# A two-layer graph kernel on one core: the second layer falls behind the first in two steps, in iterations 4 to 6, instead of in one step in iterations 8 and 9

## The edit

`DEEP` becomes 4, so that the same change of order comes four graphs earlier, and it takes three iterations: iteration 4 has only the first half of `go` of graph 2 as second layer work on TensorE, iteration 5 the other half and `ag` of graph 2, iteration 6 all of graph 3 and two `u`. `BY_DMA` becomes 8 and `TILED` 3; with `TILED` also `SQUARES`, from which the second norm's variance comes from ScalarE's squares. Iterations 7 and on are `deep_iteration`, which is unchanged. The hunks stand in the order constants, GpSimd, ScalarE (its lists, then where they are called), VectorE, TensorE; VectorE and TensorE call their lists in the same way.

```diff
     DVE_LOW = 2
     STEADY = 3
 
-    DEEP = STEADY + 5
-
-    BY_DMA = DEEP + 3
-
-    TILED, TILED_END = DEEP - 2, GRAPHS - 3
+    DEEP = STEADY + 1
+
+    BY_DMA = DEEP + 4
+
+    TILED, TILED_END = DEEP - 1, GRAPHS - 3
 
     SQUARES, SQUARES_END = TILED, GRAPHS - 1
 
...
                 normalise_second(later(k, DEEP + 1, 3))
                 low_v(k)
                 add_bias(k)
-                if k == DEEP:
+                if k <= DEEP + 1:
                     low_xt(k + 2)
-                low_xt(k + 3)
+                if k > DEEP:
+                    low_xt(k + 3)
                 low_at(k - 1)
 
             gp.wait_ge(s_bk, 16)
...
                 normalise_first(k - 1)
                 high_xt(k + 2)
                 high_v(k)
-                if k < DEEP - 1:
-                    high_x1(k - 1)
-                else:
-                    store_x1(k - 1)
-
-            def first_deep_iteration(k):
+                high_x1(k - 1)
+
+            def without_second_layer(k):
                 exponentials(k)
                 high_e(k)
                 copy_xw(k)
...
                 high_u(k + 1)
                 normalise_first(k - 1)
                 store_x1(k - 1)
+                high_xt(k + 2)
                 high_v(k)
+
+            def with_late_second_layer(k):
+                exponentials(k)
+                high_g(k - 3, 0)
+                high_e(k)
+                copy_xw(k)
+                high_at(k - 2)
+                high_g(k - 3, 1)
+                score_sums(k + 1)
+                high_u(k + 1)
+                normalise_first(k - 1)
+                store_x1(k - 1)
                 high_xt(k + 2)
+                high_v(k)
                 high_xt(k + 3)
 
-            def second_deep_iteration(k):
+            def with_two_u(k):
+                high_x1(k - 3)
                 exponentials(k)
                 copy_xw(k)
                 high_at(k - 2)
                 high_e(k)
                 score_sums(k + 1)
                 high_u(k + 1)
-                high_x1(k - 3)
                 high_g(k - 3, 0)
                 high_g(k - 3, 1)
                 score_sums(k + 2)
...
             high_x1(1)
             for k in range(STEADY, DEEP):
                 iteration(k)
-            first_deep_iteration(DEEP)
-            second_deep_iteration(DEEP + 1)
-            for k in range(DEEP + 2, LAST - 1):
+            without_second_layer(DEEP)
+            with_late_second_layer(DEEP + 1)
+            with_two_u(DEEP + 2)
+            for k in range(DEEP + 3, LAST - 1):
                 deep_iteration(k)
             high_x1(LAST - 4)
             exponentials(LAST - 1)
...
                     transpose_x(k + 3)
                 transpose_x(k + 4)
 
-            def first_deep_iteration(k):
+            def without_second_layer(k):
                 degree_inverse(k - 3)
                 aggregate(k - 3)
+                low_x1(k - 2)
                 second_sum(k - 3)
                 edge_weights(k)
                 second_statistics(k - 3)
                 hops(k - 1)
                 first_sum(k - 1)
+                first_statistics(k - 1)
+                transpose_adj(k + 2)
                 low_u(k + 1)
-                first_statistics(k - 1)
                 row_inverse(k)
                 inner_hop(k)
+                transpose_x(k + 4)
+
+            def with_late_second_layer(k):
+                edge_weights(k)
+                low_g(k - 3, 0)
+                hops(k - 1)
+                first_sum(k - 1)
+                first_statistics(k - 1)
                 transpose_adj(k + 2)
+                low_g(k - 3, 1)
+                low_u(k + 1)
+                row_inverse(k)
+                inner_hop(k)
                 transpose_x(k + 4)
 
-            def second_deep_iteration(k):
+            def with_two_u(k):
+                transpose_x1(k - 3)
+                degree_inverse(k - 4)
+                aggregate(k - 4)
+                low_x1(k - 3)
+                second_sum(k - 4)
                 edge_weights(k)
+                second_statistics(k - 4)
                 hops(k - 1)
                 first_sum(k - 1)
                 first_statistics(k - 1)
                 low_u(k + 1)
-                transpose_x1(k - 3)
-                low_x1(k - 3)
+                low_g(k - 3, 0)
                 transpose_adj(k + 2)
-                low_g(k - 3, 0)
-                transpose_x(k + 4)
                 low_g(k - 3, 1)
                 low_u(k + 2)
                 row_inverse(k)
                 inner_hop(k)
+                transpose_x(k + 4)
 
             def deep_iteration(k):
                 transpose_x1(k - 3)
...
                 eu_product(k)
                 broadcast_si(k + 1)
                 ag_product(k - 2)
-                if k < DEEP - 1:
-                    transpose_x1(k - 1)
-
-            def first_deep_iteration(k):
+                transpose_x1(k - 1)
+
+            def without_second_layer(k):
                 vh_product(k)
                 ev_product(k - 1)
                 u_product(k + 1)
                 eu_product(k)
                 broadcast_si(k + 1)
-
-            def second_deep_iteration(k):
+                go_product(k - 2, 0)
+
+            def with_late_second_layer(k):
+                vh_product(k)
+                ev_product(k - 1)
+                go_product(k - 3, 1)
+                u_product(k + 1)
+                eu_product(k)
+                broadcast_si(k + 1)
+                ag_product(k - 3)
+
+            def with_two_u(k):
                 vh_product(k)
                 ev_product(k - 1)
                 u_product(k + 1)
```

More of the change, by code:

```diff
@@ L1375, in _ @@
                 iteration(k)
-            first_deep_iteration(DEEP)
-            second_deep_iteration(DEEP + 1)
-            for k in range(DEEP + 2, LAST):
+            without_second_layer(DEEP)
+            with_late_second_layer(DEEP + 1)
+            with_two_u(DEEP + 2)
+            for k in range(DEEP + 3, LAST):
                 deep_iteration(k)
```

## The computation

```python
def layer0(X, A):                       # graph attention, then K = 3 hops
    Xw = X @ Wv + bv
    sj, si = Xw @ aw[:d, 0], Xw @ aw[d:, 0]
    e = leaky_relu(sj[:, None, :] + si[:, :, None] + ab[0], 0.2)
    alpha = A * exp(e)
    T = alpha / (sum(alpha, -1, keepdims=True) + 1e-12)
    H, Xk = 0, X
    for k in range(3):
        H = H + Xk @ Wk[k] + bk[k]
        Xk = T @ Xk
    return relu(H)

def layer1(x, adj, W):                  # W is 256 x 512
    agg = (adj @ x) / maximum(sum(adj, -1, keepdims=True), 1e-6)
    return relu(concatenate([x, agg], 2) @ W.T)

x = layernorm(x + layer0(x, adj))
x = layernorm(x + layer1(x, adj))
```

## Baseline

| what | value |
|---|---|
| time, median of 3 runs | 411.67 us (410.95 to 412.01) |
| the profiled execution's own time | 412.12 us |
| span of its trace | 410.2 us |
| TensorE (PE) busy in the span | 390.3 us, 95% |
| VectorE (DVE), GpSimd (POOL), ScalarE (ACT) busy | 81%, 76%, 71% |
| share of the chain that ended last that is PE | 83% |
| PE busy in 55-100 us, and granted clock | 45.0 of 45.0 us, 1.00 |
| PE busy in 100-112 us, and granted clock | 10.31 of 12.0 us, 1.00 |
| PE busy in 112-124 us, and granted clock | 6.41 of 12.0 us, 1.00 |
| PE busy in 124-136 us, and granted clock | 11.52 of 12.0 us, 0.86 |
| PE busy in 136-184 us, and granted clock | 48.0 of 48.0 us, 1.00 |
| one 128x512 subtraction (`low`) on POOL, and on DVE | 1.30 us, 0.68 us |
| first store of `x1` (L600), first load of its tiles (L255) | at 102.2 us, at 105.4 us |

### One profiled run, no edit

The page is one execution under the profiler, slowest core; times in us unless marked ns, Lnnn a source line. Parts: engine busy times, 40 slices in busy tenths (PEclk is TensorE's granted clock), DMA queues, the critical chain, the costliest instruction groups (busy, mean ns, idle before and its releaser), DMA issues.

```text
span 410.2 us, 8201 instructions
## 1 busy us (share of the span) xinstructions
PE 390.3 (95%) x2407; PEld 346.5 (84%) x2407; DVE 330.2 (81%) x891; ACT 291.7 (71%) x657; POOL 309.9 (76%) x493
## 2 busy tenths in 40 slices
PE   8999999999858999999999999999999999999992
PEld 5888899999647888999899888899899888898881
DVE  4587888888854888889888888889888888777865
ACT  3667677666463878877777878877777878877564
POOL 1246788778690888888888888888888888878745
PEclk9999999999998999999999999999999999999997
DMA  7754344433462468666667776786666776542002
GB/s 186 154 92 103 83 103 105 97 86 70 135 154 55 95 153 149 162 140 141 136 162 142 160 159 145 149 154 148 136 149 146 157 134 120 114 97 72 23 31 77
DMA packets 156017, 49.98 MB, mean 122 GB/s; under 512 B 130243, under 2 KB 155204, under 8 KB 155974
## 3 DMA queue, kind: packets, MB, share of 16 engines
q1 hardware_dynamic: 146400, 43.15, 49.6%
q10 hardware_dynamic: 9574, 6.32, 5.7%
HBM read 35.00 MB, written 14.44 MB: 121 GB/s over the span
## 4 chain that ended last, share of the span: by engine, by line
PE 83%; POOL 4%; ACT 4%; issue 4%; DVE 2%; POOLq 2%; DVEq 0%; ACTq 0%
PE vh_ps L1164 30%; PE go_ps L1164 29%; PE u_ps L1164 11%; PE e_ps L1164 10%; PE ta_ps L1173 1%; POOL xw L389 1%; PE vh_ps L1206 1%; POOLq L339 1%; PE go_ps L1178 1%; ACT z L505 1%; POOL v_lo L331 1%; POOL xt_lo L331 1%; POOL res L414 1%; ACT squares L609 1%; PE u_ps L1202 0%
## 5 line engine op out<-in xcount | busy, mean ns | idle before, releaser
L331 POOL TENSOR_TENSOR v_lo<-v,v_hi 128x512 fp32r<-128x512 f32 x30 | 38.9, 1297 | 19.7 <-ACT v_hi L477 19.4
L331 POOL TENSOR_TENSOR at_lo<-at,at_hi 128x512 fp32r<-128x512 f32 x32 | 41.5, 1298 | 7.1 <-ACT at_hi L477 7.1
L902 DVE SCALAR_TENSOR_TENSOR e_ps<-e_ps,row_inv,xw 128x256 f32<-128x256 f32 x64 | 28.3, 488 | 22.8 <-PE e_ps L1164 22.7
L1164 PE MATMUL vh_ps<-w_lo,xt_hi 128*128 128x512 f32 x128 | 43.5, 421 | 1.8 <-DVE v L975 1.8
L389 POOL TENSOR_TENSOR xw<-xw,bias 128x512 f32<-128x512 f32 x32 | 41.5, 1297 | 2.4 <-ACT xw L515 2.4
L331 POOL TENSOR_TENSOR xt_lo<-xt,xt_hi 128x512 fp32r<-128x512 f32 x30 | 38.8, 1297 | 5.0 <-ACT xt_hi L477 5.0
L554 ACT ACTIVATE xwx<-go_ps 128x256 f32<-128x256 f32 x60 | 22.6, 376 | 28.0 <-PE go_ps L1164 28.0
L1164 PE MATMUL go_ps<-wax_lo,x1t_hi 128*128 128x512 f32 x120 | 38.2, 400 | 3.7 <-DVE x1t_lo L782 3.6
L578 ACT ACTIVATE x<-y,ln_shift,ln_rstd 128x256 f32<-128x256 f32 x64 | 35.0, 596 | 7.2 <-POOL ln_shift L340 7.2
L331 POOL TENSOR_TENSOR et_lo<-et,et_hi 128x512 fp32r<-128x512 f32 x29 | 37.7, 1301 | 2.9 <-ACT et_hi L477 2.9
L1164 PE MATMUL vh_ps<-w_hi,xt_lo 128*128 128x512 f32 x128 | 39.9, 393 | 0.0
(11 more groups left out here) (170 smaller groups left out, 1252.6 us busy)
## 6 DMA issues: line engine op xcount, KB each, us to landing
x<-in_x SPq DMA_DIRECT2D x32, 256.0 KB, 2.8
adjs<-in_adj SPq DMA_DIRECT2D x128, 64.0 KB, 3.0
result<-res SPq DMA_DIRECT2D x31, 256.0 KB, 3.0
xs<-in_x SPq DMA_DIRECT2D x120, 64.0 KB, 2.7
x_rows<-x ACTq DMA_DIRECT2D x23, 256.0 KB, 4.8
x1s<-x_rows SPq DMA_DIRECT2D x92, 64.0 KB, 2.8
si_all<-si_rows SPq DMA_DIRECT2D x21, 128.0 KB, 4.2
wk<-in_L_gnn_Wk SPq DMA_DIRECT2D x3, 256.0 KB, 5.7
```

The lines of the kernel that those rows point to most:

```text
L331: nc.gpsimd.tensor_tensor(dst, src, hi.bitcast(f32), ALU.subtract).then_inc(finished, 1)
L902: nc.vector.scalar_tensor_tensor(e_ps[:, b], e_ps[:, b], row_inv[:, b:b + 1], xw[:, c % 2, b, D:2 * D], ALU.mult, ALU.add).then_inc(v_h, 1)
L1164: last = nc.tensor.matmul(dst, lh[:, kb, rows], rh[:, kb], start=first, stop=True, skip_group_check=True)
```

## Measured

New time over old: 0.9781, so faster.

The changed kernel took 402.93 us (median of 4 runs, 402.39 to 403.30) beside 411.50 us for the kernel before (410.95 to 412.01): a ratio of 0.9781, 95% interval 0.9764 to 0.9799, or 8.6 us less. The profiled execution took 403.30 us, with a span of 401.5 us.

What follows compares the result with a forecast made beforehand. TensorE was taken to bound the kernel. Iterations 4 to 9 could lose 12.0 us (78.7 to a 66.7 floor); less 3.2 of waits leaves 8.8, so 411.7 - 8.8 = 402.9, predicted as 403.0 us, range 400.5 to 407.0.

Steps and rivals of the forecast that it cites:

- TensorE bounds the kernel outside the change of order: Whole kernel except the change of order: TensorE's matmuls lie back to back; a deep iteration takes 11.5 us.
- a floor of 66.7 us: Iterations 4 to 9 without a wait: 66.7 us instead of 78.7, 12.0 below before, about 1.5 of it transposes and spreads.
- Three waits remain: New order: si waits about 1.4 us in iteration 4, eu about 1 in 5, u about 0.7 in 6; 3.2 us taken off.
- The round trip of `x1` through DRAM stays hidden: x1 of graph 3, stored before iteration 5 and wanted in 6: its DRAM trip stays hidden; no size given.
- The 3.65 us wait goes because its transpose comes first: x1's transpose comes first in VectorE's list, so the 3.65 us wait for x1t_lo goes, and the clock's fall with it.
- The strongest way to a slower kernel: Waits of iterations 4 to 6 add up, clock falls to 1.2 GHz, deep iterations lose 0.4 us: 413.5 us; slower, chance 0.03.
- The number: Whole kernel: 411.7 - 8.8 = 402.9 us, predicted as 403.0, range 400.5 to 407.0; chance of faster 0.94.

## Afterwards

### Why the prediction was right

The main cause of the 8.6 us is one wait and what it did to the clock: together 5.3 us. In iteration 9 of the old order the VectorE transpose of `x1` stood behind `low_u`, the low half of `u`, and so behind `u` on TensorE, though it needs nothing of it. TensorE then idled 3.65 us for `x1t_lo`, the low half of the transposed `x1`, and the next products ran partly at 1.2 GHz. The kernel before with nothing but `x1` moved to the front of the lists of iteration 9 took 406.5 us instead of 411.8, 5.3 us less. The changed kernel with only that place of `x1` undone took 409.0 us instead of 402.9, 6.1 us more; 0.3 us of this is the difference between two series of runs, by the kernel before that ran in both (411.50 and 411.84 us).

Point by point:

- *TensorE bounds the kernel outside the change of order.* Right. From iteration 10 on both kernels need the same 276.7 to 276.8 us, and a deep iteration takes 11.5 us in both.
- *Iterations 4 to 9 have a floor of 66.7 us, 12.0 below before, of which about 1.5 are transposes and spreads that TensorE drops.* The floor itself was not run. The 1.5 us come out: four iterations of 12.03 us become deep ones of 11.54, which is 2.0 us, and the new order keeps one more transpose and one more spread on TensorE, which gives back 0.5 (0.4 for the transpose, by an iteration of 12.03 us against one of 11.62 without it, and 0.14 for the spread). Moving the order by four graphs measured 2.3 us for the old order and 2.5 to 2.8 us for the new one, in both with 0.3 us that lie ahead of iteration 3, where the kernels do not differ. The rest of the 12.0 us, 10.5, was waits and clock before. The profile lists 7.7 us of idle time for the five waits and the clock cost 1.64. Counted from row to row, the five waits and the slower first products behind three of them cost 8.9 us, and with the clock that is the 10.5.
- *Three waits remain: about 1.4 us for `si` in iteration 4, 1 us for `eu` in 5, 0.7 us for `u` in 6.* Right in place and releaser, each a little too long: they measured 1.26, 0.90 and 0.51 us, 2.7 together. The three terms add up to 3.1, while the sum of the prediction takes 3.2. What waits cost is more than the idle time that is listed. The long wait of 3.65 us lies between rows that begin 4.04 us apart, where 0.24 us is their usual distance, so it cost 3.8; and the first products behind a wait start slower: half of `u` takes 82.23 - 81.41 = 0.82 us behind one instead of 0.72. So iterations 4 to 9 took 70.2 us where 66.7 + 3.2 = 69.9 were forecast: waits forecast too long and priced too low all but cancel.
- *The round trip of `x1` through DRAM stays hidden.* Right. `x1` of graph 3 is stored from 64.8 us, its tiles are loaded from 68.9 us, and VectorE takes them up at 76.9 us, right after its previous operation.
- *The 3.65 us wait goes because its transpose comes first, and the fall of the clock with it.* Right, and both moves of `x1` show it. The clock's part was 1.64 us: from the start of `go` over `u` to the start of `eu` it took 130.34 - 124.48 = 5.86 us before and takes 4.22 us now.
- *The strongest way to a slower kernel: the waits add up, the clock falls, and late exponentials delay every deep iteration by 0.4 us, to 413.5 us.* It did not come: iterations 7, 8 and 9 take 11.5 us each. Its price has no row behind it either; 24 times 0.4 us on 402.9 is 412.5, and the 1.0 us more is not worked out.
- *The number.* 402.9 us came out of 411.7 - 8.8. The kernel before took 411.5 in the comparison and the gain was 8.6 us, so two differences of 0.2 us cancel: that the figure fits to 0.1 us is luck. That the gain fits to 0.2 us rests on parts that were found where they were forecast, with the two errors in the waits in opposite directions.

Falling behind in two steps, which the change is named for, is its smallest part. At the old place the new three-iteration order took 405.8 us, and the old order with `x1` in front 406.5 us; only 0.7 us lies between them (1.0 us between their profiles). The waits fall from 4.1 us (1.64, 1.49, 0.74 and 0.21) to 2.8 us, and 0.5 us of that is given back by one more transpose and one more spread on TensorE. So, in rough parts that add up to the 8.6 us: 5.3 us for the place of `x1` in the lists, 0.7 us for falling behind in two steps, and 2.5 us for doing it four graphs earlier (2.8 by the medians of two series, in which the kernel before differs by 0.3).

### What to carry to other kernels

Where a list on an in-order engine holds an operation that waits for TensorE, everything behind it waits for TensorE too. Put what feeds the next product and is already there in front of such an operation. When the work of a pipeline's change of order is laid out, write the lists of all engines side by side with measured durations: the three waits that were left came out within 0.2 us each in that way. And price a long wait with the clock: 3.65 us of listed idle time on TensorE cost 5.3 us.

### What the runs showed of the hardware

The wait was 3.65 us in all three kernels that had it (the kernel before, its order moved to iterations 4 and 5, and the new order with `x1` late), although the waits ahead of it differed (1.64, 1.5 and 0.7 us in the first two, 1.26, 0.90 and 0.51 us in the third): it is the length of a chain of six operations on two engines. Behind each of the three the granted clock fell, to 0.86 over 12 us or to 0.70 to 0.74 over 3 us, and from the start of `go` to that of `eu` it took 5.86 or 5.87 us instead of 4.22. Around the waits of 0.5 to 1.6 us alone, in all the kernels, the granted clock was 1.00 in every 12 us stretch, even where waits of 1.64, 1.49 and 0.74 us came within 10 us of one another (the kernel before with `x1` in front). So behind the waits of 0.5 to 1.6 us no loss to the clock shows.
